# Tokens in natural order in an attention and experts kernel, with values, layer norm, zero fill, scatters and experts placed anew

### Which function is being tuned?

```python
# x: (16, 256, 128); H = 16 heads of 8; E = 8 experts, 128 -> 512 -> 128
xn = layernorm(x)
q, k, v = (xn @ W.T + (xn @ Bm.T @ A.T) * 2 for each of q, k, v)
s = einsum('bhqd,bhkd->bhqk', q, k) / sqrt(8) + slopes * (i - j) + causal_mask
attn = (softmax(s) @ v) @ Wp.T
choice = argmax(softmax(xn @ Wr + br))
ffn = 0
for e in range(8):
    xi = xn * (choice == e)
    ffn = ffn + relu(xi @ W1[e] + b1[e]) @ W2[e] + b2[e]
out = x + attn * silu(ffn)
```

### Which lines change?

The tokens of a sequence keep their natural order in the stacks: a block is 64 neighbouring tokens, so that the operands and outputs of the projection, the scores, the maxima, the masks and the values' product are contiguous where they had steps. ScalarE writes the values straight into the block-diagonal tile, with two instructions, one sequence ahead and not two. GpSimd takes half of the later layer norm tiles from ScalarE. The zero fill of the sorted rows is cut in three; the scatters are spread over three sequences; the experts start 15 units later, every second unit; the gathers start one sequence later, four of them ahead of the third part. VectorE takes the remainder of the projection one unit earlier.

```diff
-FIRST_PLACE = 2 * NU + 2
-PLACES = [divmod(FIRST_PLACE + 11 * t // 5, NU) for t in range(SLOT_TILES + 1)]
+FIRST_PLACE = 3 * NU + 6
+PLACES = [divmod(FIRST_PLACE + 2 * t, NU) for t in range(SLOT_TILES + 1)]
 TILE_AT = {place: t for t, place in enumerate(PLACES)}
 QUADS = (SLOT_TILES + 3) // 4
-TURN_AT = {PLACES[max(4 * q - 2, 0)]: q for q in range(1, QUADS)} | {(2, 1): 0}
+ROWS_PLACE = divmod(FIRST_PLACE - 1, NU)
+TURN_AT = {PLACES[max(4 * q - 2, 0)]: q for q in range(1, QUADS)} | {ROWS_PLACE: 0}
...
-GATE_AT = {divmod(FIRST_GATHER * NU + 8 + 5 * c, NU): c for c in range(CHUNKS)}
+GATE_AT = {divmod(FIRST_GATHER * NU + 9 + 5 * c, NU): c for c in range(CHUNKS)}
...
-SCATTERED_BEFORE, SCATTERED = 10, {0: 22, 1: NT}
+SCATTERED_BEFORE, SCATTERED = 4, {0: 13, 1: 22, 2: NT}
...
+            def zero_rows(c):
+
+                tiles = slice(c * SLOT_TILES // 3, (c + 1) * SLOT_TILES // 3)
+                sp.dma_start(xs_dram.rearrange("(p r) d -> p r d", p=P)[:, tiles],
+                             zeros[:, :].unsqueeze(1).to_broadcast([P, SLOT_TILES // 3, D])).then_inc(S["zeros_out"], 16)
...
+            load_stacks(0)
             sp.wait_ge(S["zero_src"], 1)
-            sp.dma_start(xs_dram.rearrange("(p r) d -> p r d", p=P),
-                         zeros[:, :].unsqueeze(1).to_broadcast([P, SLOT_TILES, D])).then_inc(S["zeros_out"], 16)
-            load_stacks(0)
+            zero_rows(0)
...
             load_stacks(1)
+            zero_rows(1)
...
             load_stacks(2)
+            zero_rows(2)
...
-            def spread_v(b):
-                r = b % 2
-                wait(pool, "pv_ps", (b - 1) * NPV)
-                wait_act_emptied(pool, "v", b)
-                v = v_ring[:, r].rearrange("p n h d -> p (n h) d")
-                pool.tensor_tensor(v_halves[r][:, :, :, 0:DH], v.unsqueeze(2).to_broadcast([P, NBLK * NP, 2, DH]),
-                                   of_half.unsqueeze(1).unsqueeze(3).to_broadcast([P, NBLK * NP, 2, DH]),
-                                   ALU.mult).then_inc(S["vdiag_done"], 1)
+            def normalise(n):
+                pool.tensor_scalar(xn_all[:, n, :], x_all[:, n, :], rstd[:, n:n + 1], nmr[:, n:n + 1], ALU.mult, ALU.add).then_inc(S["xn_pool"], 1)
...
-            spread_v(0)
-            third_part(2)
-            third_part(3)
+            pool.wait_ge(S["nmr_done"], 2)
+            for n in range(NT // 4, NT, 2):
+                normalise(n)
+                if n in (20, 26):
+                    third_part(2 + n // 26)
...
             scatter(0, SCATTERED_BEFORE)
             for i in range(NB):
-                if i + 1 < NB:
-                    spread_v(i + 1)
-                if i + AHEAD < NB:
+                if i in SCATTERED:
+                    n0, n1 = SCATTERED.get(i - 1, SCATTERED_BEFORE), SCATTERED[i]
+                    scatter(n0, n0 + 4)
                     third_part(i + AHEAD)
-                if i in SCATTERED:
-                    scatter(SCATTERED.get(i - 1, SCATTERED_BEFORE), SCATTERED[i])
+                    scatter(n0 + 4, n1)
+                elif i + AHEAD < NB and i not in GATHERED:
+                    third_part(i + AHEAD)
...
-                    gather(GATHERED.get(i - 1, 0), GATHERED[i])
+                    n0, n1 = GATHERED.get(i - 1, 0), GATHERED[i]
+                    gather(n0, n0 + 4)
+                    if i + AHEAD < NB:
+                        third_part(i + AHEAD)
+                    gather(n0 + 4, n1)
...
             def keep_v(b):
-                wait(act, "vdiag_done", b - 1)
+                wait(act, "pv_ps", (b - 1) * NPV)
                 bank, emptied = wait_act_full(act, "v", b)
-                act.activation(v_ring[:, b % 2].rearrange("p n h d -> p (n h d)"), bank[:, 0:T], ACT.Copy).then_inc(emptied, 1)
+                for a in range(2):
+                    half = slice(HALF * a, HALF * (a + 1))
+                    last = act.activation(v_halves[b % 2][half, :, a, 0:DH], bank[half, 0:T].rearrange("p (c d) -> p c d", d=DH), ACT.Copy)
+                    if a == 0:
+                        last.then_inc(S["v_half_done"], 1)
+                last.then_inc(emptied, 1)
...
-                for n in range(4 * g, 4 * g + 4):
+                for n in (4 * g + 1, 4 * g + 3):
                     normalise(n)
...
-                        if u == PROJECT + 3:
+                        if u == PROJECT + 2:
...
-                    if u == PROJECT + 1 and i + AHEAD < NB:
-                        remainder(i + AHEAD)
...
-                    if (i, u) in TILE_AT:
-                        t = TILE_AT[i, u]
-                        if t < SLOT_TILES:
-                            relu(t)
-                        if t > 0:
-                            keep_y(t - 1)
+                    if TILE_AT.get((i, u), SLOT_TILES) < SLOT_TILES:
+                        relu(TILE_AT[i, u])
+                    if u == PROJECT and i + AHEAD < NB:
+                        remainder(i + AHEAD)
+                    if TILE_AT.get((i, u), 0) > 0:
+                        keep_y(TILE_AT[i, u] - 1)
...
-                by_block = xnT_all[:, b, :].rearrange("p (k i) -> p i k", k=NBLK)
                 for n in range(2):
-                    last = pe.matmul(bank[:, n * T:(n + 1) * T], w_eff[:, n, :], by_block, start=(n == 0), stop=True, skip_group_check=True)
+                    last = pe.matmul(bank[:, n * T:(n + 1) * T], w_eff[:, n, :], xnT_all[:, b, :], start=(n == 0), stop=True, skip_group_check=True)
...
-                    pe.matmul(bank[to, c * ln_u:(c + 1) * ln_u], q[rows, p, n::NBLK], blocks(k[rows, p, :], 0, n + 1),
+                    pe.matmul(bank[to, c * ln_u:(c + 1) * ln_u], q[rows, p, n * BLK:(n + 1) * BLK], k[rows, p, 0:(n + 1) * BLK],
...
-                    last = pe.matmul(bank[to, 0:ln_u * len(pairs)].rearrange("p (c k) -> p c k", k=ln_u)[:, :, n::n + 1], ident_b[rows, rows],
+                    last = pe.matmul(bank[to, 0:ln_u * len(pairs)].rearrange("p (c k) -> p c k", k=ln_u)[:, :, n * BLK:], ident_b[rows, rows],
...
-                    pe.matmul(bank[rows, c * ln_u:(c + 1) * ln_u], k[rows, p, kb::NBLK], blocks(q[rows, p, :], kb, NBLK),
+                    pe.matmul(bank[rows, c * ln_u:(c + 1) * ln_u], k[rows, p, kb * BLK:(kb + 1) * BLK], q[rows, p, kb * BLK:],
...
-                    last = pe.matmul(bank[rows, 0:ln_u * len(pairs)].rearrange("p (c k) -> p c k", k=ln_u)[:, :, 0::n + 1], ident_b[rows, rows],
+                    last = pe.matmul(bank[rows, 0:ln_u * len(pairs)].rearrange("p (c k) -> p c k", k=ln_u)[:, :, 0:BLK], ident_b[rows, rows],
...
-                        by_block = pv_bank[32 * j:32 * j + 32, g * T:(g + 1) * T].rearrange("p (k i) -> p i k", k=NBLK)
-                        last = pe.matmul(by_block[:, :, kb:NBLK], v_diag[b % 2][:, kb, p, :],
+                        last = pe.matmul(pv_bank[32 * j:32 * j + 32, g * T + kb * BLK:(g + 1) * T], v_diag[b % 2][:, kb, p, :],
...
+                by_block = bank[0:3 * NP, :].rearrange("p (a n k) -> p n a k", a=2, n=NBLK)
                 for n in range(NBLK):
-                    last = pe.matmul(bank[0:3 * NP, n::NBLK], nmax[b % 2][:, n].rearrange("p c h -> p (c h)"), ident_b, start=(n == 0),
-                                     stop=True, skip_group_check=True)
+                    last = pe.matmul(by_block[:, n], nmax[b % 2][:, n].rearrange("p c h -> p (c h)"),
+                                     ident_b.rearrange("p (a k) -> p a k", a=2), start=(n == 0), stop=True, skip_group_check=True)
...
-                    if i + 2 < NB and u == VALUES_OF:
-                        project_v(i + 2)
+                    if i + 1 < NB and u == VALUES_OF:
+                        project_v(i + 1)
...
-    rise = slope.reshape(NP, 2).T[:, :, None] * (np.arange(T) % NBLK * BLK + np.arange(T) // NBLK)
+    rise = slope.reshape(NP, 2).T[:, :, None] * np.arange(T)
```

More of the change, by code:

```diff
@@ L110, in bank_uses @@
         if g == 0:
-            act += [("v", 0), ("v", 1)]
+            act.append(("v", 0))
     for b in range(2):
@@ L129, in bank_uses @@
                 act.append(("o2T", i - 1))
-            if i + 2 < NB and u == VALUES_OF:
-                act.append(("v", i + 2))
+            if i + 1 < NB and u == VALUES_OF:
+                act.append(("v", i + 1))
             if i > 0 and u == OUT:
@@ L212, in program @@
         s_all = xnT_all[:, :, :].rearrange("p b (j d) -> p (b j) d", d=D)
-        v_ring = sb("v_ring", [P, 2, NBLK, NP, DH])
         stats = sb("stats", [P, NT, 6])
@@ L261, in program @@
         names = """weights_in x_in0 x_in1 x_in2 x_in3 zero_src zeros_out lora_ps w_eff_done experts_in
-            var_done std_done nmr_done dve_seq xn_vec xn_act lg_ps lg_done part1_done part2_done part3_done
+            var_done std_done nmr_done dve_seq xn_vec xn_pool xn_act lg_ps lg_done part1_done part2_done part3_done
             qk1_out0 qk1_out1 qk2_out0 qk2_out1 qk3_out0 qk3_out1
@@ L265, in program @@
```

(43 more changed lines are left out.)

### What did one profiled run look like?

How to read it: one execution, slowest core, us unless ns; L and a number is a source line. 1 busy time by engine, 2 the same in 40 slices (tenths; PEclk the granted TensorE clock), 3 DMA queues, 4 the chain that set the end, 5 groups by cost and what they waited for, 6 DMA issues and landing times.

```text
span 413.8 us, 12674 instructions
## 1 busy us (share of the span) xinstructions
PE 361.2 (87%) x5178; PEld 249.6 (60%) x5178; DVE 214.9 (52%) x483; ACT 218.0 (53%) x381; POOL 109.9 (27%) x113
## 2 busy tenths in 40 slices
PE   6799599996899898998989989899899667679993
PEld 2589465573577675776757767576665334445551
DVE  4821798624355555554455555555554654785201
ACT  1367016542475665665657666566645445446661
POOL 2202173786011100111001111011114558773200
PEclk9655589998699999998999999999999696898996
DMA  7996559553132223321424132332315324521100
GB/s 220 225 274 204 202 181 399 178 159 122 50 99 76 92 82 109 99 90 40 114 90 118 59 96 78 103 99 63 97 53 161 96 76 129 154 74 31 29 27 27
DMA packets 58920, 48.39 MB, mean 117 GB/s; under 512 B 4584, under 2 KB 53352, under 8 KB 58864
## 3 DMA queue, kind: packets, MB, share of 16 engines
q1 hardware_dynamic: 56816, 43.39, 34.5%
q0 software_dynamic: 2048, 4.20, 3.6%
HBM read 25.29 MB, written 21.89 MB: 114 GB/s over the span
## 4 chain that ended last, share of the span: by engine, by line
PE 70%; DVE 9%; POOL 7%; issue 6%; ACT 4%; DMA 4%; DVEq 0%; ACTq 0%; POOLq 0%
PE bank L998 12%; PE bank L1049 11%; PE bank L1098 9%; PE bank L1106 8%; PE bank L928 7%; POOL sorted_rows L452 5%; PE bank L1006 5%; PE bank L942 3%; PE bank L1082 2%; PE bank L1068 2%; PE bank L978 2%; DVE row_max L702 2%; PE bank L919 2%; ACT probs L595 1%; PE bank L1059 1%
## 5 line engine op out<-in xcount | busy, mean ns | idle before, releaser
L702 DVE TENSOR_REDUCE row_max<-bank 128x2 f32<-128x512 f32 (+3 forms) x176 | 109.7, 639 | 64.5 <-PE bank L986 64.3
L595 ACT ACTIVATE probs<-bank 128x512 f32<-128x512 f32 (+1 forms) x176 | 95.3, 557 | 64.0 <-PE bank L1006 63.6
L998 PE MATMUL bank<-q_stack,k_stack 64*64 64x64 bf16 (+3 forms) x1024 | 78.8, 267 | 13.0 <-DVE rem L674 11.3
L1049 PE MATMUL bank<-probs,v_diag 128*32 128x64 f32 (+3 forms) x1024 | 71.3, 322 | 13.1 <-ACT probs L595 12.5
L978 PE MATMUL bank<-k_stack,q_stack 54*64 54x64 bf16 (+3 forms) x1024 | 81.1, 273 | 1.1 <-DVE row_max L702 1.0
L998 PEld LDWEIGHTS bank<-q_stack,k_stack 64*64 64x64 bf16 x1024 | 46.2, 145 | 38.4 <-issue 30.6
L438 POOL TENSOR_TENSOR parts<-rem,parts 128x512 bf16<-128x512 f32 x16 | 18.5, 1158 | 148.5 <-ACT parts L522 148.5
L986 PE MATMUL bank<-cb 64*64 64x128 bf16 (+2 forms) x352 | 56.8, 319 | 0.0
L812 DVE TENSOR_TENSOR hT<-bank,w_slots 128x512 f32<-128x512 f32 x39 | 27.0, 692 | 55.0 <-PE bank L1098 55.0
L1006 PE MATMUL bank<-cb 64*64 64x128 bf16 (+2 forms) x352 | 55.0, 307 | 0.0
L1049 PEld LDWEIGHTS bank<-probs,v_diag 128*32 128x32 f32 x1024 | 23.8, 111 | 45.8 <-ACT probs L595 23.0
(11 more groups left out here) (113 smaller groups left out, 403.5 us busy)
## 6 DMA issues: line engine op xcount, KB each, us to landing
qk_parts<-parts SPq DMA_DIRECT2D x32, 192.0 KB, 2.9
q_stack<-qk_parts SPq DMA_DIRECT2D x32, 192.0 KB
k_stack<-qk_parts SPq DMA_DIRECT2D x32, 192.0 KB
qk_parts<-parts SPq DMA_DIRECT2D x32, 128.0 KB, 2.9
w_all<-w_experts SPq DMA_DIRECT2D x8, 512.0 KB, 7.8
sorted_rows<-zeros SPq DMA_DIRECT2D x1, 2496.0 KB, 11.6
expert_rows<-y_slot SPq DMA_DIRECT2D x39, 64.0 KB, 1.5
xs_slot<-sorted_rows SPq DMA_DIRECT2D x9, 256.0 KB, 3.2
```

What stands on the lines that cost most here:

```text
L595: act.activation(probs[:, g % PROBS, 0:w], bank[:, 0:w], ACT.Exp).then_inc(emptied, 1)
L702: dve.tensor_reduce(row_max[b % 2][:, n, pairs[0]:pairs[-1] + 1], bank[:, 0:ln_u * len(pairs)].rearrange("p (c k) -> p c k", k=ln_u), AX.X ...
L998: pe.matmul(bank[rows, c * ln_u:(c + 1) * ln_u], k[rows, p, kb::NBLK], blocks(q[rows, p, :], kb, NBLK), start=(c == 0), stop=False, skip_g ...
L1049: last = pe.matmul(by_block[:, :, kb:NBLK], v_diag[b % 2][:, kb, p, :], probs[:, (b * NU + w) % PROBS, c * ln_u:(c + 1) * ln_u], start=(kb ...
```

### How long did it take before?

| | before |
|---|---|
| median time, us | 415.79 |
| profiled execution, its time, us | 416.0 |
| its span, us | 413.8 |
| mean granted TensorE clock (share of full speed) | 0.901 |

### What did the forecast say?

TensorE, busy 361.2 of 413.8 us, was taken to set the time. Savings of 13, 8, 15 and 22 us sum to 58; less 10 to 12 given back, the forecast was 368 us, range 352 to 393.

### What happened to the run time?

Change in run time: -10.1%.

The changed kernel takes 373.82 us (median of four runs, 372.48 to 376.32) against 415.64 us (the kernel before, now in four runs); the ratio is 0.8994, with a 95% interval of 0.893 to 0.9058. It is 41.8 us faster. Ratios leave out the runs that fell into a slower state of the chip, which medians contain.

A forecast was written before the change was run, and what follows sets the result against it.

The forecast's parts named there:

- The projection's contiguous read: TensorE's projection reads its 256-column fp32 operand without a step, saving about 1 us a sequence, some 13 us in all.
- The masks' stepped output: Mask matmuls writing 128 columns without a step lose half their 0.10 us, about 0.5 us a sequence, 8 us.
- The values' product: If the stepped bank write costs a third of four matmuls' 0.94 us, 1 us a sequence, 15 us; least certain term.
- The waits: TensorE's four waits sum to 33 us; earlier remainder, later row loads and moved gathers remove two thirds, 22 us.
- The give-back: 10 to 12 us returned for ScalarE's second values evacuation, its shorter distance to use, and latencies, bank rings and weight copies.
- The slow case: ScalarE and the values' shorter distance cause waits every sequence, clock falls to 1.2 GHz for stretches: 424 us; slower chance 0.03.

### Why was the prediction right, and which of its terms were not?

The main cause of the 41.8 us, with somewhat more than half of it, is that TensorE, which the loop waits for, reads and writes contiguous columns. With that alone in the kernel before, the time fell by 24.6 us (392.48 against 417.07); with only the new places of experts, scatters, gathers, values and layer norm, columns still in steps, it fell by 18.4 us (398.65). The two add up. Of the placings' part, the traces put 11.1 us into the last five sequences, where two stops of TensorE went, and 4.8 us into the first two sequences, where GpSimd's scatters had held up the chain. The prediction said 368 us (352 to 393); 373.8 us was measured. Point by point:

- **The projection's contiguous read, 13 us, was right in kind and nearly in size.** The chain's piece fell from 1.93 to 1.06 or 1.13 us, and giving the step back to the projection alone cost 10 us. The Trainium skill ("SBUF — State Buffer", the note on cachelines) says that SBUF is read at full rate while accesses fall on the same 16-byte line; the old operand stepped 256 bytes per element. By that rule the read slows, and the trace agrees, 634 against 464 ns a record.
- **The masks' stepped output, 8 us, was oversized.** The prediction halved each mask's time on the chain, in every sequence. The step does double a mask's time there, 0.10 against 0.05 us, but giving it back cost only 5 us, where the chain's rows (0.6 us in 16 sequences) add up to nearly 10. The chain's saving was counted as if TensorE were the limit in every sequence, and in the last five it isn't: it is busy there for 7.6 of 10 us from 320 on and for 7.8 from 330 on. In the profiled runs the step cost 4.0 us over sequences 2 to 10, where the rows give 5.4, and 0.4 us over the last five, where they give 3. With stepped masks its waits shrank, those for the exponentials from 7.1 to 5.8 us and those for the maxima from 4.4 to 3.6.
- **The values' product, 15 us, was wrong; this is the step that failed.** The prediction read four of its matmuls of 256 columns at 0.94 us and owed a third of that to the stepped output. With only this output stepped again, the kernel took 373.06 us, no more than without, and a record took 399 against 397 ns. The row was read without its clock: TensorE had been busy for only 0.41 of the 2.00 us from 186 to 188, and the granted clock over the piece was 0.53, the lower of the two levels, while the rows of the projection and of the experts' product, read beside it, ran at 1.00. At full clock the same product with the same step took 0.57 us, in 13 of the 14 pieces between 130 and 300 us, and so did all seven without the step. The 0.37 us were the clock's and not the step's. "PSUM — Partial Sum Buffer" of the Trainium skill, in its specifications, says that any non-contiguous pattern slows matmuls significantly. By that rule the product would have slowed; the bf16 masks agree with it, this fp32 product does not, and the measurement decides.
- **A term was missing: the stacks' columns and the turned maxima.** The scores' weight load fell from 145 to 106 ns, a 64-column score from 232 to 195 ns, and the turned maxima from 326 to 220 ns. What is left of 24.6 us after the projection and the masks is about 10 us. It was not measured alone, so how it divides is open. By luck it roughly made up for the product's missing 15 us, and that is why the total came out close.
- **The waits, 22 us, came to 18, but from other places.** The prediction named TensorE's waits for VectorE's remainder, for the sorted rows and, behind the gathers, for the exponentials, and counted two thirds of them as gone. The wait for the remainder (11.3 us) did vanish. Yet with the remainder one unit later again the ratio was 0.8994, the same to within some 3 us: more than half of the wait had already gone with the experts' new spacing, 3 coincidences where there were 7, and other waits gave way for the rest. The wait for the sorted rows did not vanish, as the prediction said it would; it is 5.4 us against 4.8 and only lies later, because the load stands behind another one on SyncE. What was right are the gathers: ScalarE's 11.2 us of waiting for them is gone, and with it TensorE's two stops of 4.0 and 6.1 us; the stretch from sequence 11 to the end is 11.1 us shorter with the placings alone. What the sum did not have is the first two sequences: GpSimd's scatters were 44% of the chain there and no longer lie on it, and the placings alone made this stretch 4.8 us shorter. The traces show this; no run moved the gathers or the scatters alone.
- **The give-back, 10 to 12 us, cannot be shown by itself.** The prediction took it off the sum for latencies and for ScalarE's added work. The terms measured above are differences of whole kernels and already contain it: 10, 5, about 10 and 18 us add up to 43 without any. What the trace shows of it is small: a new wait of 3.9 us on the divided output stands ahead of the projection, with the placings alone too, and in the profiled run the head, up to the loop's first projection, is 3 us longer, where the first load of the maxima took 5 us.
- The slow case, a granted clock that falls for stretches, did not come. In the tail the clock rose, as the two stops went after which TensorE had worked at 0.55 to 0.59 of full speed.

### What carries over to other kernels?

Where TensorE is the chain, look first at the access patterns of its operands: compare two rows with the same number of columns, one with a step and one without, before anything is moved. Take a term from the usual length of a piece and not from one row, look up the granted clock over that row first, and multiply it only by the stretches in which that engine is the limit. A wait is worth what the run gains when it alone goes. A load issued in the same place as its consumer exposes its whole latency, however early its data is ready: here 3.4 us of DMA, 8 us after the last scatter began.

### What did the runs show of the hardware?

A stepped output doubled a bf16 mask matmul on the chain (0.10 against 0.05 us) and left an fp32 product of 256 columns as it was (399 against 397 ns), though there the columns stepped by 256 bytes. Why it is so no run shows; the two differ in data type and in shape. A weight load of 64 bf16 columns read with a step of 8 bytes took 145 ns against 106 without, and 144 ns in the kernel with the placings alone. After TensorE had stood still for 4.0 us its granted clock was 0.55 for the next 4.5 us. After 2.0 us in which it was busy for 0.41 it was 0.53 over the next product, and the piece took 0.94 us in place of 0.57.
